# A two-block graph network: a set-up in another order, and dense steps dealt to other places

**Trace summary.** One profiled execution on the slowest core, in us unless ns is written; L12 is line 12 of the kernel. 1 busy time (PEld: TensorE's weight loads), 2 busy tenths in 40 slices (PEclk: granted clock), 3 DMA queues, 4 the chain that ended last, 5 costly groups with the idle time before them and its releaser, 6 DMA issues. The chain is left out here.

```text
span 1435.8 us, 20336 instructions
## 1 busy us (share of the span) xinstructions
PE 1175.0 (82%) x5814; PEld 777.8 (54%) x5814; DVE 985.7 (69%) x2623; ACT 722.7 (50%) x1977; POOL 876.9 (61%) x805
## 2 busy tenths in 40 slices
PE   0459959979999989999999889999999788339760
PEld 0036746646655766666665645555556566237650
DVE  5657726646655569989999777667665688679760
ACT  0216747756455877877778822222222578404330
POOL 5777777767777777778720077770000777506775
PEclk9969989989999999999999899999999799559995
DMA  5646758757877456667775322222211233103321
GB/s 124 121 147 201 182 113 183 181 168 217 260 243 214 151 155 199 211 207 219 221 226 187 108 74 60 59 61 62 52 50 44 76 101 113 60 22 89 100 66 34
DMA packets 192394, 192.47 MB, mean 134 GB/s; under 512 B 30652, under 2 KB 153445, under 8 KB 192044
## 3 DMA queue, kind: packets, MB, share of 16 engines
q1 hardware_dynamic: 163588, 167.00, 39.7%
q0 software_dynamic: 25184, 21.18, 5.9%
q10 hardware_dynamic: 3512, 2.99, 1.0%
HBM read 142.59 MB, written 66.19 MB: 145 GB/s over the span
## 5 line engine op out<-in xcount | busy, mean ns | idle before, releaser
L555 POOL DMA_INDIRECT G<-l_d,slot_i x98 | 102.6, 1046 | 175.1 <-issue 175.1
L555 POOL DMA_INDIRECT G<-y_d,slot_i x98 | 114.7, 1171 | 122.4 <-issue 122.4
L750 PE MATMUL BK<-CBM,V 128*128 128x512 f32 (+1 forms) x400 | 180.0, 593 | 0.0
L742 PE MATMUL BK<-CBM,V 128*128 128x512 f32 (+1 forms) x400 | 172.3, 584 | 0.0
L1261 DVE TENSOR_TENSOR CBM<-CBM,EW 128x2048 f32<-128x2048 f32 (+1 forms) x50 | 112.4, 2248 | 76.0 <-ACT EW L952 64.6
L1304 DVE TENSOR_TENSOR_SCAN EW<-FLG,EW,BK 128x512 f32<-128x512 uint8 x96 | 120.5, 1255 | 58.7 <-PE BK L750 32.8
L670 PEld LDWEIGHTS BK<-KC,pT 128*128 128x128 f32 x782 | 107.0, 199 | 77.1 <-issue 67.2
L611 POOL DMA_INDIRECT out<-CBM,lead_i x98 | 98.4, 1004 | 82.3 <-ACT CBM L1056 52.8
L670 PE MATMUL BK<-KC,pT 128*128 128x129 f32 x782 | 116.0, 286 | 33.1 <-DVE Z L1238 33.1
L1280 DVE SCALAR_TENSOR_TENSOR CBM<-TYP,EW 128x512 f32<-128x512 uint8 (+1 forms) x200 | 122.9, 678 | 27.7 <-PE BK L742 26.8
L555 POOL DMA_INDIRECT G<-in_x,src_i x98 | 111.1, 1133 | 34.3 <-issue 29.6
(11 more groups left out here) (313 smaller groups left out, 2558.2 us busy)
## 6 DMA issues: line engine op xcount, KB each, us to landing
CBM<-cb_d SPq DMA_DIRECT2D x48, 1024.0 KB, 7.3
XB<-in_x SPq DMA_DIRECT2D x130, 192.0 KB
out<-Z SPq DMA_DIRECT2D x130, 192.0 KB, 2.1
xs_d<-G SPq DMA_DIRECT2D x24, 256.0 KB, 7.0
hT_d<-EW SPq DMA_DIRECT2D x24, 256.0 KB
h_d<-EW SPq DMA_DIRECT2D x24, 256.0 KB
EW<-hT_d SPq DMA_DIRECT2D x24, 256.0 KB, 3.8
EW<-xs_d SPq DMA_DIRECT2D x24, 256.0 KB, 7.5
```

Source lines behind the costliest of these rows:

```text
L555: g_.indirect_dma_start(out=to[:, t, :], out_offset=None, in_=table, in_offset=bass.IndirectOffsetOnAxis(ap=idx[:, t:t + 1], axis=0), boun ...
L742: last = nc.tensor.matmul(u, V[2][:, r * D:(r + 1) * D], TYPED[q % 3][:, r % B * 512:r % B * 512 + c], start=False, stop=(r == R - 1))
L750: last = nc.tensor.matmul(u, V[l][:, b * D:(b + 1) * D], cb[:, b, :], start=False, stop=(b == B - 1))
```

**Starting point.**

- time, median of 3 runs: 1438.52 us (1437.14 to 1441.67)
- profiled execution, its own time: 1437.54 us
- its span: 1435.8 us
- busy share PE, DVE, ACT, POOL: 82%, 69%, 50%, 61%
- PE busy, tenths in 40 slices of 35.9 us: 0459959979979999989999999889999999788339760

**Task.**

```python
# x: (50000, 128); 12,500 edges (src, dst, type of 8), sorted by dst
x = layernorm(x + L0(x)); x = layernorm(x + L1(x))
# L0: h = x @ W_emb + b_emb; twice:
#   W[r] = sum_b w_coe[r, b] * bases[b]                  # 4 bases
#   msg = (h @ W[etype])[src] * norm[dst]
#   h = relu(batchnorm(segment_sum(msg, dst) + h @ self_loop))
# L1: RGCN: W[r] = sum_b comp[r, b] * basis[b]           # 20 bases
#     h = sum_r mean over edges of type r of x[src] @ W[r] + x @ root + bias1
#     GAT, 4 heads: softmax over the edges of a node and its self-loop
#     out = segment_sum(alpha * (h @ gat_w)[src]) + gat_bias
```

**Change tried.** Source and type of the edges are loaded by ScalarE's queue beside SyncE's, and the 20 bases by SyncE instead of ScalarE. The embedding and batch-norm products come ahead of the products of the 20 bases, which now alternate between two banks. The square root waits no longer behind their copies. The bias of the bases is computed straight into 32 partitions, by a weight tile `WB` with blocks of columns set, and the bf16 parts are taken in place: subtracting steps that are 0 or -1 by partition leave each partition its own part, so that nothing goes through DRAM. Attention's score columns come last. The types' weights are moved through DRAM in layer 0's first steps. 11 of the 13 dense steps between layers 0 and 1 are dealt to layer 0, and `EARLY` goes from 6 to 3.

```diff
-        EARLY = 6
+        EARLY = 3
-        DENSE = {0: lambda s: 3 if s < 12 else 1, "relations": 0, "between": (0, 13, 2), 1: lambda s: 1 + int(s % 3 == 0), 2: lambda s: 0}
+        DENSE = {0: lambda s: 3 + int(s % 2 == 0) if s < 12 else 1 + int(s % 3 == 0), "relations": 0, "between": (0, 2, 2), 1: lambda s: 1 + int(s % 3 == 0), 2: lambda s: 0}
...
         def _(sp):
-            for k, a in enumerate((dst, src, etype)):
-                sp.dma_start(ei[0:T - 1, k * P:(k + 1) * P],
-                             a[0:LE].rearrange("(t e) -> t e", e=P)).then_inc(edges_loaded, 16)
-                sp.dma_start(ei[T - 1:T, k * P:k * P + TAIL], a[LE:E].unsqueeze(0)).then_inc(edges_loaded, 16)
+            sp.dma_start(ei[0:T - 1, 0:P], dst[0:LE].rearrange("(t e) -> t e", e=P)).then_inc(edges_loaded, 16)
+            sp.dma_start(ei[T - 1:T, 0:TAIL], dst[LE:E].unsqueeze(0)).then_inc(edges_loaded, 16)
...
+            sp.wait_ge(blocks_zeroed, 1)
+            for j in range(PART):
+                sp.dma_start(CB[j * R:(j + 1) * R, j * NB:(j + 1) * NB], comp).then_inc(bases_loaded, 16)
+                sp.dma_start(cut(BT[j * NB:(j + 1) * NB, :], D), basis[:, j * IP:(j + 1) * IP, :]).then_inc(bases_loaded, 16)
...
-            sp.wait_ge(parts_taken, 9)
-            sp.dma_start(wr_d, SR).then_inc(parts_stored, 16)
...
-            sp.wait_ge(dve_weights, 5)
-            for k in range(3):
-                sp.dma_start(B3[k:k + 1, :], B3h[:, k * BRW:(k + 1) * BRW]).then_inc(bias_ready, 16)
-            sp.wait_ge(bias_parts, 3)
-            for k in range(3):
-                sp.dma_start(bv_d[k * B:(k + 1) * B, :].rearrange("b f -> (b f)").unsqueeze(0), BRH[k]).then_inc(bias_parts_stored, 16)
-            sp.wait_ge(bias_parts_stored, 3 * 16)
-            for i in range(3):
-                n = 3 if i < 2 else 2
-                sp.dma_start(BVH[3 * i * B:(3 * i + n) * B, :], bv_d[0:n * B, :]).then_inc(bias_ready, 16)
-            sp.wait_ge(bias_ready, (3 + 3) * 16)
...
+                    if s == 0:
+                        sp.wait_ge(parts_taken, 9)
+                        sp.dma_start(wr_d, SR).then_inc(parts_stored, 16)
+                        sp.wait_ge(score_columns, 1)
+                    if s == 1:
+                        sp.wait_ge(parts_stored, 16)
+                        for j in range(PART):
+                            sp.dma_start(cut(Wr[j * IP:(j + 1) * IP, :], D), wr_d[j * R:(j + 1) * R, :].rearrange("r (i o) -> i r o", o=D)
+                                         ).then_inc(parts_moved, 16)
...
         def _(pe):
-            pe.wait_ge(bases_loaded, 2 * PART * 16)
-            nc.tensor.transpose(BK[4][0:PART * NB, 0:PART * R], CB, ident[0:PART * R, 0:PART * R]).then_inc(bases_combined, 1)
-            pe.wait_ge(parts_taken, 1)
-            for q in range(8):
-                if q >= 4:
-                    pe.wait_ge(parts_taken, q - 2)
-                nc.tensor.matmul(BK[1 + q % 4][0:PART * R, :], CT, BT[:, q * 512:(q + 1) * 512], start=True, stop=True).then_inc(bases_combined, 1)
-            pe.wait_ge(parts_taken, 9)
-            pe.wait_ge(act_weights, 2)
+            pe.wait_ge(act_weights, 1)
+            pe.wait_ge(dve_weights, 1)
             nc.tensor.matmul(BK[1][:, :], wT[:, 0:D], bs[:, 0:B * D], start=True, stop=True)
...
-            nc.tensor.matmul(BK[3][:, :], wbc[:, 0:P], bs[:, 0:B * D], start=True, stop=True)
+            for b in range(B):
+                nc.tensor.matmul(BK[3][0:8 * B, 0:D], WB[:, b * 8 * B:(b + 1) * 8 * B], bs[:, b * D:(b + 1) * D],
+                                 start=(b == 0), stop=(b == B - 1))
             nc.tensor.matmul(BK[2][:, 3 * D:4 * D], wbc[:, P:2 * P], gw[:, :], start=True, stop=True).then_inc(weight_products, 1)
+            pe.wait_ge(bases_loaded, 2 * PART * 16)
+            nc.tensor.transpose(BK[4][0:PART * NB, 0:PART * R], CB, ident[0:PART * R, 0:PART * R]).then_inc(bases_combined, 1)
+            for q in range(8):
+                pe.wait_ge(parts_taken, max(q, 1))
+                nc.tensor.matmul(BK[(0, 7)[q % 2]][0:PART * R, :], CT, BT[:, q * 512:(q + 1) * 512], start=True, stop=True
+                                 ).then_inc(bases_combined, 1)
...
-            pe.wait_ge(bias_ready, (3 + 3) * 16)
+            pe.wait_ge(parts_taken, 9)
...
         def _(act):
+            act.wait_ge(edge_tiles_set, 1)
+            for k, a in enumerate((src, etype)):
+                act.dma_start(ei[0:T - 1, (k + 1) * P:(k + 2) * P], a[0:LE].rearrange("(t e) -> t e", e=P)).then_inc(edges_loaded, 16)
+                act.dma_start(ei[T - 1:T, (k + 1) * P:(k + 1) * P + TAIL], a[LE:E].unsqueeze(0)).then_inc(edges_loaded, 16)
...
+            act.wait_ge(dve_weights, 1)
+            nc.scalar.activation(vt[:, :], vt[:, :], ACT.Sqrt).then_inc(act_weights, 1)
             act.wait_ge(bases_combined, 1)
...
-            act.wait_ge(dve_weights, 1)
-            nc.scalar.activation(vt[:, :], vt[:, :], ACT.Sqrt).then_inc(act_weights, 1)
...
+            for full, rest, part, k, to in ((full_v, rest_v, part_v, 0, BVH), (full_b, full_b, part_b, 2, B3)):
+                for step, a in ((k, full), (k + 1, rest)):
+                    link(nc.vector.tensor_copy(part, a))
+                    link(nc.vector.scalar_tensor_tensor(out=rest, in0=part, scalar=part_steps[0:full.shape[0], step:step + 1],
+                                                        in1=a, op0=ALU.mult, op1=ALU.add))
+                nc.vector.tensor_copy(to[:, :], rest).then_inc(bias_parts, 1)
```

More of the change, by code:

```diff
@@ L75, in gnn_program @@
         ch_d = dram("ch_d", (8 * B, EP), bf16)
-        bv_d = dram("bv_d", (3 * B, D), bf16)
         cb_d = [dram(f"cb{l}_d", (B, EP)) for l in range(2)]
@@ L116, in gnn_program @@
         BVH = sb("BVH", [8 * B, D], bf16)
+        part_steps = sb("part_steps", [8 * B, 4])
         A8 = sb("A8", [P, 2 * H])
@@ L145, in gnn_program @@
         CR = [a.bitcast(bf16) for a in places(ATT, 8 * B, [256] * 2)]
-        PAIRS = [(i, j) for i in range(3) for j in range(3) if i + j < 4]
+        PAIRS = [(i, j) for j in range(3) for i in range(3) if i + j < 4]
         CI = V[0], V[1]
         TYPED = [CBM[:, k * B * 512:(k + 1) * B * 512] for k in range(3)]
-        (Wemb, rt, gbb, attb, wcb, slf, sc, vt, wT, wbc, BR, BRV, Cm, IM, tmp, FBC, fld, bs, bn4) = places(
-            CBM, P, [D, D, D, 2 * D, 2 * R * B, 2 * D, 2 * D, 2 * D, 2 * D, 2 * P, BRW, B * D, P, D, D, 2 * T, 2 * T, 2 * B * D, 8 * D])
+        (Wemb, rt, wcb, slf, sc, vt, wT, wbc, BR, WB, Cm, IM, FBC, fld, bn4, bs, gbb, attb, tmp) = places(
+            CBM, P, [D, D, 2 * R * B, 2 * D, 2 * D, 2 * D, 2 * D, 2 * P, BRW, 8 * B * B, P, D, 2 * T, 2 * T, 8 * D, 2 * B * D, D, 2 * D, D])
         bng, bnb, bnm, bnv = (bn4[:, k * 2 * D:(k + 1) * 2 * D] for k in range(4))
@@ L167, in gnn_program @@
         WSH = [CNT[:, k * B * P // 2:(k + 1) * B * P // 2].bitcast(bf16) for k in range(3)]
[L168 to L171, removed]
+        rest_c = OH[:, 0:B * P]
+        full_v, rest_v, part_v = Q1[0:8 * B, 0:D], Q1[0:8 * B, D:2 * D], Q1[0:8 * B, 2 * D:2 * D + D // 2].bitcast(bf16)
+        full_b, part_b = Q1[0:3, 320:320 + BRW], Q1[0:3, 320 + BRW:320 + 3 * BRW // 2].bitcast(bf16)
         PART = 4
@@ L210, in gnn_program @@
         coefs_ready, coefs_stored, coefs1_ready, coefs1_stored = (sem(n) for n in ("coefs_ready", "coefs_stored", "coefs1_ready", "coefs1_stored"))
-        parts_ready, bias_parts, bias_parts_stored = sem("parts_ready"), sem("bias_parts"), sem("bias_parts_stored")
+        parts_ready, steps_set, bias_parts, score_columns = sem("parts_ready"), sem("steps_set"), sem("bias_parts"), sem("score_columns")
         weight_products, act_weights, dve_weights = (sem(n) for n in ("weight_products", "act_weights", "dve_weights"))
-        dense_weights, dense_products, bias_ready = (sem(n) for n in ("dense_weights", "dense_products", "bias_ready"))
+        dense_weights, dense_products = sem("dense_weights"), sem("dense_products")
         blocks_zeroed, bases_loaded, bases_combined, parts_taken, parts_stored, parts_moved, relation_done = (
@@ L527, in _ @@
             g_.memset(ones, 1.0)
+            g_.memset(part_steps[:, :], -1.0)
+            g_.memset(WB, 0.0)
             g_.memset(ones3[:, :], 1.0).then_inc(pool_tick, 1)
@@ L531, in _ @@
                              pattern=[[-1, P]], channel_multiplier=1).then_inc(ident_ready, 1)
+            for k, first in enumerate((3 * B, 6 * B, 1, 2)):
+                last = g_.affine_select(out=part_steps[:, k:k + 1], in_=part_steps[:, k:k + 1], compare_op=ALU.is_gt, fill=0.0,
+                                        base=1 - first, pattern=[[0, 1]], channel_multiplier=1)
+            last.then_inc(steps_set, 1)
             g_.iota(iota_i[:, :], pattern=[[P, T]], base=0, channel_multiplier=1)
@@ L646, in _ @@
             nc.tensor.matmul(BK[2][:, 2 * D:3 * D], wT[:, D:2 * D], gw[:, :], start=True, stop=True)
-            pe.wait_ge(dve_weights, 1)
```

(44 more changed lines are left out.)

**Outcome.** New time over old: 0.9884, so faster.

| | before | after |
|---|---|---|
| time, median (range) | 1438.33 us (1437.14 to 1441.67) | 1422.41 us (1420.4 to 1424.22) |
| ratio, 95% interval | | 0.9884 [0.9867, 0.9901] |
| span of the profiled execution | 1435.8 us | 1422.5 us |

The kernel is 15.9 us faster (1.2%); 26 us were forecast. The profiled execution of after took 1424.22 us, the longest of its four, so the spans differ by 13.3 us only. The set-up ends about where it was forecast to, near 71 us. The timeline of after, 0 to 110 us, has the lines that answer to the earlier trace rows: the edges are there at 13.47 us, the reciprocal of the batch norm waits for nothing, and layer 0 starts at 69.29 us, 26.0 us earlier.

A forecast was written before the change was run, and what follows sets the result against it. GpSimd's unbroken indirect transfers were taken to set layer 0's end, with 13 dense steps then delaying layer 1. 1438.5 us less 30 for layer 1's earlier start plus 4 given back made 1412 us, range 1400 to 1429.

The forecast's parts named there:

- layer 1 starts 30 us earlier: Between the layers: with eleven dense steps moved into layer 0, layer 1 starts near 492 instead of 522 us.
- the pace of GpSimd's gathers gives back 4 us: Layer 1: lookups among the gathers make a group about 11.6 us of GpSimd, slightly over a step, returning some 4 us.
- the new set-up lets layer 0 start 24 us earlier: Set-up: earlier edges, no square-root wait and a shorter path bring TensorE's layer 0 start from 95.3 to near 71 us.
- little of this arrives by itself: Layer 0: the earlier start alone brings little, because GpSimd's chain gains only the 3.6 us of the edges.
- the head start pays for the moved steps: Layer 0: the 24 us of earlier start and TensorE's gaps roughly hold eleven dense steps, 37 us at 3.4 us each.
- the way to the other side: Layer 0: TensorE, not GpSimd, paces it; moved steps end it 30 us later, time is 1445 us; slower had 0.04.
- the first gather of h rows would come near 478 us: Start of layer 1's gathers: they start when the h table is stored, near 478 us, with 12 lookups fewer before them.
- the forecast of landings: Before layer 1: group 0's gathered rows have landed near 486 us, while the two remaining dense steps run.

**Why the prediction was right in direction and too large.**

Forecast were 1412 us, 26 us less than before; measured were 1422.41 us against 1438.33, 15.9 us less (ratio 0.9884 [0.9867, 0.9901]). The forecast was a sum: layer 1 starts 30 us earlier, and the pace of GpSimd's gathers gives back 4 us. In the profiled executions the first term came as forecast at layer 1's first transposes (31.2 us); the second was mis-sized: from there to layer 1's last product 17.7 us were given back.

The main cause of the gain: in the kernel before, 13 dense steps of 3.40 us each stood between layers 0 and 1 and held TensorE for some 44 us, while GpSimd had already gathered the first rows of layer 1. With 11 of them moved into layer 0, layer 1's last product comes 299 us after the first gather of h rows instead of 312 us. That gather itself hardly moved (483.1 and 482.5 us), because the new set-up's earlier start made room for the moved steps in layer 0 (without it, the gather came at 493.8 us). 12.9 us of the one and 0.6 of the other are the 13.4 us by which layer 1 ended earlier; nothing is won or lost behind it (13.3 us of span, 15.9 us by the medians).

- **That the new set-up lets layer 0 start 24 us earlier: right.** It started 26.0 us earlier, at 69.3 us. The parts were as priced: edges at 13.5 us, no wait for the square root, no way through DRAM. Some 5 of the 26.0 us are a difference between executions: the same old set-up, in the kernel with the dealing alone, ended at 89.8 instead of 95.3 us.
- **That little of this arrives by itself: right, and shown.** With the set-up alone the kernel was 4.4 us faster (ratio 0.9967 [0.9954, 0.9981]). TensorE reached the 11th group 33.7 us earlier and then waited 31.3 us in one piece for rows that GpSimd gathers only after its 98 writes to the slot table.
- **That the head start pays for the moved steps: right.** With the dealing alone layer 0's last product came 12.4 us later (478.5 us against 466.1) and the kernel gained 6.8 us (0.9955 [0.9925, 0.9985]). With both, layer 0's last product stayed where it was (467.1 and, in a second execution, 463.1 us), so the way to the other side, a layer 0 that ends 30 us later, did not come. The whole change is shown to be worth more than either part: its interval lies below both of theirs. The two alone come to 11.2 us, the whole to 15.9; that it is worth more than their sum is not clearly shown, as the interval of the dealing alone is too wide.
- **That the first gather of h rows would come near 478 us, when the table is stored and with fewer lookups before it: right about the store, wrong about the lookups.** The gather waits for the last store of the table; it started 2.7 us after that store was issued at 479.8 us (in a second execution at 478.4, 2.6 us after it). With three groups looked up early instead of six, GpSimd only stands idle for 18.25 us before it. Six early groups cost nothing: 0.9868 [0.984, 0.9895] against 0.9884 [0.9867, 0.9901], not told apart.
- **That layer 1 starts 30 us earlier: right for its first transposes, not for its first product.** The transposes of its first group came 31.2 us earlier (490.0 us against 521.1), its first product 21.0 us (507.3 against 528.3). The step left out that TensorE's list has the transposes of the second group ahead of the first group's products. The second group's gathers stood behind four lookups, and TensorE waited 11.2 us for them. Two groups gathered without lookups between them cut that wait to 1.6 us, and layer 1's first product came at 498.6 us. The first product also ran at a lower clock: TensorE had been busy 6.5 of the 21 us from 486 to 507, from 507 to 514 us the granted clock was 0.64, between the levels of 1.2 GHz (0.50) and 2.4 GHz (1.00), and the product took 1.91 us instead of 1.10.
- **That the gathers' pace gives back 4 us: this is the term that was mis-sized.** From the first transposes to the last product 17.7 us were given back: 10.1 before the first product, by the wait just told, and 7.6 in layer 1, where TensorE waited 8.4 us for gathers in five pieces. The price of a group on GpSimd was right: 98 gathers and 86 lookups started within 264.9 us, 1.45 us each, or 11.6 us for four of each. Layer 1's own step in the kernel before, without such waits, is 11.1 us (266.5 us for 24). An estimate from these numbers, 0.5 us in each of the 22 groups that have lookups among the gathers, is some 10 us and not 4. When layer 1 starts earlier, more comes back: with the two groups gathered first, layer 1's first product came 8.7 us earlier and its last within 0.2 us of where it had been, and the time could not be told apart (0.9879 [0.9856, 0.9901] against 0.9898 [0.988, 0.9916] on the same chip). With two steps in the gap, in five executions, layer 1 ended 297 to 302 us after the first gather of h rows; with 13, in two, 312 to 314 us. So of the 30 us forecast at layer 1's start only the 13 us down to that distance were kept. A forecast from there (13 us and the move of the gather, which I put at 5 us) would have been 18 us; this is hindsight.

A behaviour that the forecast of landings leaned on: a gather's row on GpSimd is not its landing. The last gather of layer 1's second group ends on GpSimd's row at 501.03 us, and the transposes that wait for it start at 506.38. The Trainium skill ("Perfetto Trace Analysis", section "DMA Instruction — SWDGE (GPSIMD)") says the same: the profiler's end of such an instruction is when its descriptors have been written, not when the data have moved. The trace agrees, by 5.35 us here, and by 1.46 us for the first group (488.51 to 489.97 us). Gathered straight behind the first, without lookups between, the second group was there 1.38 us after its row's end (496.32 to 497.70 us). With the lookups ahead of it, it took 5.35 to 6.07 us in four executions. So in the kernel after this group lost time on GpSimd's list and again in the landing. What makes a landing late is not shown: with the two groups gathered first, later groups behind lookups were there 1.45 to 7.0 us after their row's end.

Open: why seven steps between the layers measure some 7 us below the change (0.9837 [0.9807, 0.9868] against 0.9884 [0.9867, 0.9901]; the intervals just touch). Its trace shows a tail of layer 0 shorter by 2.4 us and hardly any wait for gathers (4.3 us instead of 22.9), but the profiled execution is the slowest of its four. And what sets the distance of 297 to 302 us was not separated. With two steps in the gap TensorE waits for gathers until 713 us, so their pace has a part in it; with seven it hardly waits, and the distance is 300.0 us all the same. That layer 1 took as long when the lookups ended three groups sooner does not speak against the pace: by the estimate above three groups are worth 1.4 us.

**What to carry to other kernels.**

An engine's earlier start is worth what the next fixed arrival leaves of it: look for the one-piece wait that would swallow it, and put work that stands elsewhere on the path in front of that wait; each half alone won less than half here (4.4 and 6.8 us of 15.9). When a gap between two stages is emptied, look for what limits the next stage, and price it from its own start, here from the first gather to the last product: what was won at layer 1's start came back in part as waits for gathers. And read the engine's own list for what precedes the first useful instruction, as the second group's transposes did here.

**What the runs showed of the hardware that was not expected.**

The sixteen product instructions of the 20 bases, of one shape and on the same data, took little more than half as long after the change (592 against 1061 ns). The line's own view, before and after (min/median/max ns, first and last start):

```profile
L641 PE MATMUL BK<-XD,G x16: 1061/1061/1062, 54.8 to 67.6; 80*32 80x512 f32 x16
```

```profile
L650 PE MATMUL BK<-XD,G x16: 592/592/617, 48.4 to 54.9; 80*32 80x512 f32 x16
```

The granted clock of both stretches reads 1.00 (54 to 69 us before, 48 to 56 us after). Before, TensorE had stood idle for 14.3 us ahead of them; after, it had been busy 5.96 of the 6 us from 42 to 48. With the old set-up and the new dealing they took 1061 ns again, after 10.0 us of idle time. The two kernels also write them to other banks, four before and two after. No run here settles what made the difference. At layer 0's start, after 10.4 us of waiting and a few small products, the granted clock was 0.50 (69 to 78 us), that is 1.2 GHz of 2.4, and was back at 0.98 from 78 to 90 us.

Executions with the same layer 0 ended it 5 us apart (462.6 to 467.7 us), while GpSimd's indirect transfers, mostly 1.0 us with 0.30 us between them, had single ones of up to 3.1 us at changing places. That these make the 5 us is not shown.
